# Table lookups spread over all steps with a third buffer, and one fold of partial sums moved from VectorE to GpSimd

## What was changed

The buffers of looked-up rows become three instead of two. Before, the 32 lookups of the next tile were issued in the first 20 of a tile's 32 steps, one or two a step, and the other 12 steps had none; the first of them waited until ScalarE and VectorE had finished the tile before. Now a tile's lookups are one a step, over 32 steps that end where they ended before (for the first of these tiles they are spread over the 24 steps from the start), and they wait for the tile three back. The semaphore that counts landed rows is split by the tile's parity. Stage 0 of `join`, the fold of four partial sums to two (128x1024 elements, once a group), goes to GpSimd as `halve_runs`, in the second step of the following group, for all groups but the last; VectorE keeps stages 1 and 2. The MLP's reuse of the first two row buffers is as before.

```diff
--- before.py
+++ after.py
@@ -43,7 +43,17 @@
 ALL_STEPS = GROUPS * STEPS
 RING = 6
 SCALED_BUFS = AHEAD + 1
-LOOKUP_STEPS = (PER_TILE - 3) * STEPS
+EMB_BUFS = 3
+
+
+LAST_LOOKUP = (PER_TILE - 3) * STEPS - 1
+LOOKUPS = {}
+for tile in range(1, TILES):
+    for field in range(FIELDS):
+        at = (tile - 1) * PER_TILE * STEPS + LAST_LOOKUP - (FIELDS - 1 - field)
+        if tile == 1:
+            at = -STEPS + (LAST_LOOKUP + STEPS) * field // (FIELDS - 1)
+        LOOKUPS.setdefault(at, []).append((tile, field))
 
 
 STREAM = [(step, slot) for block in range(-AHEAD, ALL_STEPS) for slot in range(BANKS)
@@ -55,6 +65,7 @@
 P_HI_SLOT, P_LO_SLOT, SUM1_SLOT = 6, 7, 9
 XE_SLOT, T_SLOT, XT_SLOT = 13, 16, 18
 JOIN_SLOT = [5, 21, 29]
+HALVING_BLOCK = 1
 Z2_SLOT, Z1_SLOT, Z2_T_SLOT = [3, 22], 6, 14
 IN1_SLOT, IN2_SLOT = (10, 12), (18, 20)
 
@@ -89,7 +100,7 @@
             return ctx.enter_context(nc.semaphore(name))
 
         ids_sb = sb("ids_sb", [P, TILES, FIELDS], mybir.dt.int32)
-        emb = sb("emb", [P, 2, FIELDS, DIM])
+        emb = sb("emb", [P, EMB_BUFS, FIELDS, DIM])
         xe = sb("xe", [P, DIM, FIELDS])
         xt = sb("xt", [P, 2, P])
         x_here = sb("x_here", [P, 2, COLS])
@@ -137,7 +148,7 @@
         wt1_sb = z[:, 0, 0:2, :]
         wt2_sb = z[:, 0, 2:4, :].rearrange("p a (b n) -> p (a b) n", n=HID2)
 
-        h1 = [emb[:, :, :, :].rearrange("p t f d -> p (t f d)").rearrange("p (o b) -> p o b", b=HALF),
+        h1 = [emb[:, 0:2, :, :].rearrange("p t f d -> p (t f d)").rearrange("p (o b) -> p o b", b=HALF),
               z[:, 0, :, :]]
         h1_hi, h1_lo = ([w[:, a * 4 * HALF:(a + 1) * 4 * HALF].rearrange("p (o b) -> p o b", b=HALF) for a in range(2)]
                         for w in (w1_hi, w1_lo))
@@ -155,7 +166,7 @@
         mlp_in = sem("mlp_in")
         out_done = sem("out_done")
         ident_ready = sem("ident_ready")
-        gathered = sem("gathered")
+        gathered = [sem("gathered_even"), sem("gathered_odd")]
         w0_zeroed = sem("w0_zeroed")
         w0_summed = sem("w0_summed")
         w1_hi_ready = sem("w1_hi_ready")
@@ -219,7 +230,7 @@
         def scalar_of(step, slot, j):
 
             d, tile = step % DIM, step // DIM
-            return emb[:, tile % 2, slot * HPB + j, d:d + 1]
+            return emb[:, tile % EMB_BUFS, slot * HPB + j, d:d + 1]
 
         def ring(step, slot):
             return g_ps[NUMBER[step, slot] % RING]
@@ -281,9 +292,9 @@
         def _(pool):
             def gather(tile, field):
                 pool.indirect_dma_start(
-                    out=emb[:, tile % 2, field, :], out_offset=None, in_=tables[field],
+                    out=emb[:, tile % EMB_BUFS, field, :], out_offset=None, in_=tables[field],
                     in_offset=bass.IndirectOffsetOnAxis(ap=ids_sb[:, tile, field:field + 1].bitcast(U32), axis=0),
-                ).then_inc(gathered, 16)
+                ).then_inc(gathered[tile % 2], 16)
 
             def add_first(step):
                 buf = scaled[:, step % SCALED_BUFS, :]
@@ -295,6 +306,12 @@
                 pool.wait_ge(gs_free, step * S_BANKS + 3)
                 pool.wait_ge(tree, step + 1)
                 pool.tensor_tensor(buf[:, 0:512], buf[:, 0:512], buf[:, 1024:1536], ALU.add).then_inc(s_summed, 1)
+
+            def halve_runs(g):
+                runs = run[:, g % 2, :, :, :]
+                pool.wait_ge(added, (g + 1) * STEPS * ACC_OPS)
+                pool.tensor_tensor(runs[:, :, 0:2, :], runs[:, :, 0:2, :], runs[:, :, 2:4, :], ALU.add)\
+                    .then_inc(runs_halved, 1)
 
             def product(g, i):
                 par, k = g % 2, SPLIT[i]
@@ -320,8 +337,6 @@
                 product(0, i)
             far_product(0)
             for g in range(-1, GROUPS):
-                tile, gt = max(g, 0) // PER_TILE, g % PER_TILE
-                more = g >= 0 and tile + 1 < TILES
                 for c in range(STEPS):
                     step = g * STEPS + c + AHEAD
                     if 1 <= step <= ALL_STEPS:
@@ -330,29 +345,28 @@
                         product(g + 2, c)
                         if c == 2:
                             far_product(g + 2)
-                    if more and gt == 0 and c == 0:
-
-                        if tile == 0:
+                    if g >= 1 and c == HALVING_BLOCK:
+                        halve_runs(g - 1)
+                    for tile, field in LOOKUPS.get(g * STEPS + c, []):
+
+                        if tile == 1 and field == 0:
                             pool.wait_ge(dense_t, 2)
-                        else:
-                            pool.wait_ge(ga_scaled, g * STEPS * A_BANKS)
-                            pool.wait_ge(added, g * STEPS * ACC_OPS)
-                    if more:
-                        start = FIELDS * (gt * STEPS + c) // LOOKUP_STEPS
-                        end = FIELDS * (gt * STEPS + c + 1) // LOOKUP_STEPS
-                        for field in range(start, min(end, FIELDS)):
-                            gather(tile + 1, field)
+                        if tile >= EMB_BUFS and field == 0:
+                            groups = (tile - EMB_BUFS + 1) * PER_TILE
+                            pool.wait_ge(ga_scaled, groups * STEPS * A_BANKS)
+                            pool.wait_ge(added, groups * STEPS * ACC_OPS)
+                        gather(tile, field)
                     if 0 <= step < ALL_STEPS:
                         add_first(step)
 
         @block.scalar
         def _(act):
             def copy_xe(tile):
-                act.wait_ge(gathered, (tile + 1) * FIELDS * 16)
+                act.wait_ge(gathered[tile % 2], (tile // 2 + 1) * FIELDS * 16)
                 if tile:
                     act.wait_ge(xt_made, tile * PER_TILE)
                 for steps in (slice(0, STEPS), slice(STEPS, DIM)):
-                    act.activation(xe[:, steps, :], emb[:, tile % 2, :, steps].rearrange("p f d -> p d f"), ACT.Copy)\
+                    act.activation(xe[:, steps, :], emb[:, tile % EMB_BUFS, :, steps].rearrange("p f d -> p d f"), ACT.Copy)\
                         .then_inc(xe_ready, 1)
 
             def copy_xt(g):
@@ -511,7 +525,9 @@
             def join(g, stage):
                 runs = run[:, g % 2, :, :, :]
                 if stage == 0:
+
                     dve.wait_ge(added, (g + 1) * STEPS * ACC_OPS)
+                    dve.wait_ge(runs_halved, g)
                     dve.tensor_tensor(runs[:, :, 0:2, :], runs[:, :, 0:2, :], runs[:, :, 2:4, :], ALU.add)\
                         .then_inc(runs_halved, 1)
                 if stage == 1:
@@ -555,7 +571,7 @@
                             relu_low(g + 1)
                         if s == SUM1_SLOT:
                             add_sum1(g + 1)
-                    for stage in range(3):
+                    for stage in range(1, 3):
                         if s == JOIN_SLOT[stage] and g >= 1:
                             join(g - 1, stage)
                     if last:
```

## What the kernel has to compute

```python
# ids (1024, 32), tables of 1000 to 125000 rows of 32 floats
e = jnp.stack([tbl_f[ids[:, f]] for f in range(32)], axis=1)       # (B=1024, 32, D=32)
def cin(x0, filters):                                            # W0 (1, 32*32, 128), W1 (1, 32*128, 128)
    prev, outs = x0, []
    for W in filters:
        z = jnp.einsum('bhd,bmd->bhmd', x0, prev)
        b, h, m, d = z.shape
        cur = jax.nn.relu(jnp.einsum('bpd,pn->bnd', z.reshape(b, h * m, d), W[0]))
        prev = cur
        outs.append(cur)
    return jnp.sum(jnp.concatenate(outs, axis=1), axis=-1)         # (B, 256)
h = jnp.concatenate([cin(e, (W0, W1)), dense_ctx], axis=1)         # (B, 272)
h = jnp.maximum(h @ W_top1 + b_top1, 0.0)
h = jnp.maximum(h @ W_top2 + b_top2, 0.0)
y = h @ W_top3
```

## Where the time went without the edit

| | |
|---|---|
| time, median of 3 runs | 1799.84 us (1796.1 to 1800.99) |
| the profiled execution: time, span | 1800.95 us, 1799.2 us |
| busy TensorE matmul / VectorE / ScalarE / GpSimd | 1707.1 / 1531.7 / 1483.2 / 1381.7 us |
| granted TensorE clock, mean | 0.994 of full speed |
| GpSimd `add_first`, 128x512, line 291 | x256, mean 1315 ns |
| GpSimd `add_second`, 128x512, line 297 | x256, mean 1351 ns, 187.3 us idle before them, 166.9 of it for ScalarE |
| GpSimd far product, 96x512, line 309 | x64, mean 1334 ns |
| ScalarE waits for the far product (line 369 for 309) | 42.7 us in 16 waits, the longest 23.1 us |
| chain that ended last | TensorE 75%, ScalarE 7%, VectorE 6%, GpSimd 4% |

### One profiled run, no edit

How to read it: one execution, slowest core, us unless ns; L and a number is a source line. 1 busy time by engine, 2 the same in 40 slices (tenths; PEclk the granted TensorE clock), 3 DMA queues, 4 the chain that set the end, 5 groups by cost and what they waited for, 6 DMA issues and landing times.

```text
span 1799.2 us, 27090 instructions
## 1 busy us (share of the span) xinstructions
PE 1707.1 (95%) x6912; PEld 1289.3 (72%) x6912; DVE 1531.7 (85%) x4004; ACT 1483.2 (82%) x5363; POOL 1381.7 (77%) x1094
## 2 busy tenths in 40 slices
PE   0499999999999999999999999999999999999987
PEld 0177777777777777777777777777777777777765
DVE  2078899898999989899988999889998989989895
ACT  1188888888888888888988898888988888888873
POOL 7289976999678876899779996899768997666630
PEclk9999999999999999999999999999999999999988
DMA  4222112222211221122112211222221121111100
GB/s 100 75 75 75 59 63 72 66 66 65 73 62 60 74 66 62 65 75 67 60 66 75 66 58 68 75 64 64 68 72 61 63 75 61 57 67 73 38 1 1
DMA packets 79503, 114.82 MB, mean 64 GB/s; under 512 B 8833, under 2 KB 30913, under 8 KB 79346
## 3 DMA queue, kind: packets, MB, share of 16 engines
q1 hardware_dynamic: 71154, 108.87, 17.0%
q0 software_dynamic: 8192, 4.21, 2.3%
HBM read 104.67 MB, written 8.39 MB: 63 GB/s over the span
## 4 chain that ended last, share of the span: by engine, by line
PE 75%; ACT 7%; DVE 6%; issue 4%; POOL 4%; DMA 2%; SPq 1%; DVEq 0%; POOLq 0%; ACTq 0%
PE g_ps L662 21%; PE g_ps L663 21%; PE g_ps L664 21%; PE c_ps L647 10%; DVE run L501 3%; ACT scaled L381 3%; ACT g_ps L390 3%; DVE run L509 2%; POOL emb L283 2%; DMA x_rows<-xt 1%; POOL z L304 1%; ACT xe L355 1%; DMA z<-x_rows 1%; POOL scaled L297 1%; PE c_ps L643 1%
## 5 line engine op out<-in xcount | busy, mean ns | idle before, releaser
L381 ACT ACTIVATE scaled<-g_ps,emb 128x128 f32<-128x128 f32 x3072 | 890.8, 421 | 46.5 <-PE g_ps L664 44.4
L662 PE MATMUL g_ps<-w_hi,p_hi 128*128 128x512 f32 x2048 | 913.9, 446 | 10.6 <-DVE run L501 5.2
L664 PE MATMUL g_ps<-w_hi,p_lo 128*128 128x512 f32 x2048 | 803.7, 392 | 0.0
L663 PE MATMUL g_ps<-w_lo,p_hi 128*128 128x512 f32 x2048 | 803.4, 392 | 0.0
L390 ACT ACTIVATE g_ps<-g_ps,emb 128x128 f32<-128x128 f32 x2048 | 594.0, 391 | 154.4 <-PE g_ps L664 154.1
L501 DVE SCALAR_TENSOR_TENSOR run<-g_ps,emb,run 128x128 f32<-128x128 f32 x2048 | 576.1, 344 | 53.5 <-PE g_ps L664 15.2
L662 PEld LDWEIGHTS g_ps<-w_hi,p_hi 128*128 128x128 f32 x2048 | 385.7, 188 | 171.6 <-issue 59.1
L297 POOL TENSOR_TENSOR scaled<-scaled 128x512 f32<-128x512 f32 x256 | 346.0, 1351 | 187.3 <-ACT scaled L381 166.9
L663 PEld LDWEIGHTS g_ps<-w_lo,p_hi 128*128 128x128 f32 x2048 | 386.0, 188 | 130.1 <-issue 60.3
L509 DVE TENSOR_TENSOR run<-g_ps,run 128x512 f32<-128x512 f32 x512 | 352.5, 689 | 114.8 <-ACT g_ps L390 93.7
L664 PEld LDWEIGHTS g_ps<-w_hi,p_lo 128*128 128x128 f32 x2048 | 385.3, 188 | 84.2
(11 more groups left out here) (83 smaller groups left out, 415.1 us busy)
## 6 DMA issues: line engine op xcount, KB each, us to landing
z<-x_rows SPq DMA_DIRECT2D x256, 256.0 KB
x_here<-x_rows SPq DMA_DIRECT2D x64, 256.0 KB
z_far<-x_rows SPq DMA_DIRECT2D x64, 192.0 KB
x_rows<-xt SPq DMA_DIRECT2D x128, 64.0 KB
emb<-tbl,ids_sb POOLq DMA_INDIRECT x256
z<-W_top SPq DMA_DIRECT2D x2, 512.0 KB, 5.4
z<-w_a SPq DMA_DIRECT2D x1, 256.0 KB, 2.5
z<-w_b SPq DMA_DIRECT2D x1, 192.0 KB, 2.6
```

The costliest lines, as they stand in the source:

```text
L381: last = act.activation(scaled[:, step % SCALED_BUFS, (at * HPB + j) * N2:(at * HPB + j + 1) * N2], ring(step, slot)[:, j * N2:(j + 1) * N ...
L662: pe.matmul(to, hi, w_hi, start=True, stop=False)
L663: pe.matmul(to, hi, w_lo, start=False, stop=False)
L664: pe.matmul(to, lo, w_hi, start=False, stop=True).then_inc(ready, 1)
```

## On the chip

Run time went up by 1.5%.

With the change the kernel takes 1825.02 us (median, 1823.45 to 1827.32), before 1799.43 us: a ratio of 1.0147, 95% interval 1.013 to 1.0163. It is 25.6 us slower. The profiled execution took 1827.32 us with a span of 1825.5 us.

A forecast was written before the change was run, and what follows sets the result against it. The prediction took TensorE to bound the kernel, with GpSimd close behind. Half of 20 us lost in slow stretches comes back, nothing elsewhere: 1799.8 - 10 = 1790 us, 8 times in 10 between 1772 and 1823.

The forecast's parts named there:

- TensorE bounds most stretches, a group takes about 25.8 us: Where the change acts, TensorE sets the pace with GpSimd close behind, about 25.8 us a group of four steps.
- GpSimd's work a group is 24.9 us, and stays under TensorE's: GpSimd's products, sums, far product, four lookups and fold take 24.9 us a group, just under TensorE's 25.8.
- VectorE loses 87 us of folds; little of that is time: VectorE loses 63 folds at 1385 ns, 87 us of work; little is time, since TensorE bounds most stretches.
- Half of the 20 us of the slow stretches comes back, nothing elsewhere, 1790 us: Three or four lookup stretches with GpSimd nearly gapless cost some 20 us together; half comes back, 1790 us.
- The other side: Products of 1658 ns or the fold eat GpSimd's 0.9 us margin; 26.3 us in 54 groups, about 1825 us; slower 0.33.

## Afterwards

### Why the prediction was wrong

**The main cause.** The change makes the kernel 25.6 us slower (1799.4 to 1825.0 us). The even schedule of one lookup a step makes GpSimd's operations fall, in nearly every group of four steps with lookups, on the two VectorE operations with both inputs in SBUF that stand close together near the end of the group (the subtraction of the far chunk and the add to the total). Each then waits for the running GpSimd operation, and takes about 1.65 us instead of 0.68. A bank of the PSUM ring comes free late, and TensorE stops once a group: a group takes 26.63 us instead of the 25.75 of an undisturbed one. With one input of just these two taken from PSUM and all else as in the change, the kernel took 1786.3 us instead of 1825.0. With the same lookups issued in pairs every second step it took 1788.8 us.

**"TensorE bounds most stretches, a group takes about 25.8 us": right, and the floor that the runs found.** An undisturbed group takes 25.75 us before and 25.77 us in the two fast variants. The loss is one stop a group on top of it: between 208 and 1504 us the matmuls waited 25.0 us in 48 stops, against 2.9 us before.

**"GpSimd's work a group is 24.9 us, and stays under TensorE's": right in sum, wrong in use.** By the measured means it is 4 x (1.296 + 1.304 + 1.341) + 1.300 + 4 x 1.119 + 2.397 = 23.9 us, and GpSimd waited about 1.8 us once a group for ScalarE. The step that failed was to decide the time by this sum. With the new lookup schedule alone, the fold left on VectorE, GpSimd was idle for 23% of that stretch and the kernel took 1850.9 us; with the lookups in pairs GpSimd was busy for 93% of it and the kernel took 1788.8 us.

**"VectorE loses 87 us of folds; little of that is time": the wrong sign.** VectorE's busy time rose from 1531.7 to 1562.9 us. The folds went, but three untouched operations grew by 2.03 us a group together. The profile before had shown the sign of it: the far subtraction took 683 ns at the least, 772 in the median and 1704 at the most, and the slow window had products of 1658 ns. I read the products as GpSimd's trouble and gave the same collision no price on VectorE: this term, put at nothing, is what the change cost.

**"Half of the 20 us of the slow stretches comes back, nothing elsewhere, 1790 us": wrong.** The slow windows did go, and the fast ones with them: nearly all windows with lookups now pass 216 to 219 records. The size was right, though: the two fast variants, at 1788.8 and 1786.3 us, were 10 and 16 us faster than the kernel before as measured beside them. So 10 us were to be had, but not by this schedule.

**The other side, "the margin of GpSimd is eaten, ScalarE waits for the far product, about 1825 us": the time was met, the way was not.** That the measured 1825.0 us is the price named for it is luck. ScalarE waited 1.6 us for the far product in the stretch from 208 to 1504 us, less than the 10.4 us before. That way is real in another kernel: with the fold alone on GpSimd and the lookups bunched as before, ScalarE waited 80.4 us for it, and the kernel took 1847.7 us. So the spreading did relieve GpSimd enough to carry the fold, which is why the whole change (1825.0 us) beats the fold alone. It does not say why it beats the lookups alone (1850.9 us): there TensorE's stop was longer, 1.0 us in place of 0.5.

**Why it is steady.** In the trace after, GpSimd waits once a group, about 1.8 us for ScalarE's scaled bank, and then runs nearly without a gap until the next such wait. Its operations thus seem to have fixed places behind that wait: the add to the total began 0.19 to 0.21 us into GpSimd's first sum in 41 of 43 cases. The number and order of lookups set where they fall: issuing each lookup one place later, with the same work, took 1878.6 us. Which of these orders is good I could not tell beforehand; my forecast for that run had the wrong direction. Why the lookups-only kernel settles in its worse pattern, and what a given order will settle in, stays open.

**The rule behind it.** The Trainium skill, SBUF — State Buffer, section "Who interferes with whom", says that a VectorE instruction with two SBUF inputs contends with a GpSimd instruction that reads SBUF, and that one with at most one SBUF input, outside some fast modes, does not. The section "Summary: rules for kernel authors" of the same page says that in such a pair the second to issue blocks fully until the first finishes. The traces agree: 1.71 us for the subtraction beside a 1.30 us product, 0.70 us at most for the whole-bank adds with a PSUM input, in every kernel, and GpSimd's sum at 1.80 us where VectorE's total had begun 0.04 us earlier. One thing does not follow from recorded starts: a sum that GpSimd ran right behind a lookup held VectorE even where VectorE had begun up to 0.60 us ahead of it.

### What to carry to other kernels

When work is spread evenly over a loop between two engines that block one another, the sum of work does not give the time: the fixed places of their operations do, and a bad one is paid in each turn of the loop. Look at the least, the median and the most of a VectorE operation's duration; where one of 0.68 us sometimes takes 1.7 us, price it at 1.7 us wherever a bank or a buffer comes due right behind it. Then either give it a PSUM operand, put it where there is slack, or try two or three orders of the other engine's work. Of these the runs show the last with a complete kernel (the pairs, 1788.8 us). The PSUM operand they show only with idle PSUM in place of the true operand; what it would cost to bring the true one there is not shown.

### What the runs showed that I had not expected

An operation's own slack decides what the blocking costs: the second fold (two partial sums to one) was stretched to 1540 ns in the kernel of 1786.3 us, in which the subtraction and the add read one input from PSUM, and no matmul waited there between 208 and 1504 us. Taken down to 691 ns by a PSUM operand of its own, it had 0.98 us of waiting for ScalarE before it. The same work in another order of one place moved the time from 1825.0 to 1878.6 us, and in pairs to 1788.8 us, a spread of 5%. In the kernel with the later lookup the second fold took 2626 ns in the mean, since it stood through two GpSimd operations that followed each other without a gap; the longest, 3977 ns, stood through three. The fold of 1024 elements took GpSimd 2.40 us; the last one, left on VectorE, took 1.21 us.
